# A four-layer vision tower: attentions 2 and 3 on half the logits, row halves in two routed layers, fills on the sync queue

**Profile.** How to read it: one execution, slowest core, us unless ns; L and a number is a source line. 1 busy time by engine, 2 the same in 40 slices (tenths; PEclk the granted TensorE clock), 3 DMA queues, 4 the chain that set the end, 5 groups by cost and what they waited for, 6 DMA issues and landing times. The chain is left out here.

```text
span 1609.6 us, 21554 instructions
## 1 busy us (share of the span) xinstructions
PE 1289.8 (80%) x7000; PEld 1013.1 (63%) x7000; DVE 673.5 (42%) x1613; ACT 430.5 (27%) x844; POOL 296.4 (18%) x363
## 2 busy tenths in 40 slices
PE   5956995489289947970989999729498799999999
PEld 4634664268289933860889999605275444459998
DVE  2452553553311144533111111156642744569991
ACT  0323441233011102420222222113413422335540
POOL 1133334441401151414000000072200000000000
PEclk8867996687589967965899999859769899999999
DMA  9233881100469811005576777211200222212221
GB/s 339 95 101 95 261 257 57 33 1 0 151 195 302 263 49 59 1 0 196 173 262 235 262 265 271 77 39 33 50 0 1 79 79 79 78 59 79 79 79 40
DMA packets 80693, 192.11 MB, mean 119 GB/s; under 512 B 16936, under 2 KB 49389, under 8 KB 74351
## 3 DMA queue, kind: packets, MB, share of 16 engines
q1 hardware_dynamic: 58078, 160.14, 31.5%
q0 software_dynamic: 9792, 20.07, 3.8%
q10 hardware_dynamic: 12752, 11.01, 2.0%
HBM read 164.78 MB, written 26.39 MB: 119 GB/s over the span
## 5 line engine op out<-in xcount | busy, mean ns | idle before, releaser
L2157 PE MATMUL ps<-kan_basis,kan_w 128*128 128x512 f32 x384 | 168.1, 601 | 8.9 <-DVE kan_basis L2137 8.9
L2165 PEld LDWEIGHTS ps<-kan_w,kan_basis 128*128 128x128 f32 x1024 | 166.4, 190 | 1.0 <-issue 1.0
L2165 PE MATMUL ps<-kan_w,kan_basis 128*128 128x192 f32 x1024 | 166.8, 326 | 0.3 <-PE ps L2165 0.3
L2137 DVE SCALAR_TENSOR_TENSOR kan_basis<-kan_knot,kan_spline 128x1024 f32<-128x1024 f32 (+1 forms) x112 | 107.3, 999 | 77.3 <-PE ps L2157 72.9
L1290 PE MATMUL ps<-m_h,m2e_w 128*128 128x128 f32 x1152 | 133.7, 277 | 7.2 <-issue 7.2
L2157 PEld LDWEIGHTS ps<-kan_basis,kan_w 128*128 128x128 f32 x384 | 74.0, 193 | 102.4 <-issue 101.9
L1290 PEld LDWEIGHTS ps<-m_h,m2e_w 128*128 128x128 f32 x1152 | 131.9, 194 | 9.3 <-issue 9.2
L1155 DVE COPY m2e_xsT<-ps 96x256 f32<-96x256 f32 x36 | 13.6, 415 | 188.6 <-PE ps L1148 188.6
L1318 ACT ACTIVATE m_h<-ps,m2e_w 128x128 f32<-128x128 f32 x144 | 41.2, 369 | 164.9 <-PE ps L1290 164.9
L246 PE MATMUL ps<-consts,xn 128*96 128x128 f32 x96 | 28.3, 403 | 58.9 <-DVE xn L210 58.9
L980 POOL DMA_INDIRECT slots_x_out<-xn,m_slots x56 | 56.4, 1006 | 79.7 <-DVE m_slots L941 63.6
(11 more groups left out here) (437 smaller groups left out, 2430.1 us busy)
## 6 DMA issues: line engine op xcount, KB each, us to landing
m2e_w<-in_e_w SPq DMA_DIRECT2D x36, 1154.0 KB, 8.1
m1e_w<-in_e_w SPq DMA_DIRECT2D x24, 672.0 KB, 7.7
m2e_w<-in_e_w SPq DMA_DIRECT2D x36, 448.0 KB, 3.9
m1e_w<-in_e_w SPq DMA_DIRECT2D x24, 576.0 KB, 8.2
kan_w<-in_kan_w SPq DMA_DIRECT2D x12, 1024.0 KB, 4.9
kan_w<-in_kan_w SPq DMA_DIRECT2D x16, 768.0 KB, 4.2
m0e_w<-in_e_w SPq DMA_DIRECT2D x32, 336.0 KB, 3.8
m0e_w<-in_e_w SPq DMA_DIRECT2D x32, 291.0 KB, 3.4
```

The source lines that it names most:

```text
L2137: dve.scalar_tensor_tensor(basis[:, b % RING, 0:n], knot[:, u, 0:n], ROUND + k, spline[:, u, 0:n], ALU.is_equal, ALU.mult).then_inc(s_basi ...
L2157: mm = pe.matmul(T.ps[:, 4 * half + j, :], w[:, i % WRING, k * HID + j * P:k * HID + (j + 1) * P], basis[:, b % RING, 0:HALF], start=start ...
L2165: mm = pe.matmul(T.ps[:, 4 * half + t, 0:D], basis[:, b % RING, c * HALF + t * P:c * HALF + (t + 1) * P], w[:, i % WRING, (2 * k + c) * D: ...
```

**Timings so far.**

- time, median of 3 runs: 1619.63 us (1612.98 to 1620.69)
- profiled execution: its time, its span: 1611.39 us, 1609.6 us
- TensorE matmul busy: 1289.8 us (80%)
- VectorE, ScalarE, GpSimd busy: 673.5, 430.5, 296.4 us
- mean granted TensorE clock: 0.856
- DMA: 192.11 MB, 119 GB/s over the span

**Task.**

```python
# attention 2: 12 heads of 16, q = k = v, causal within each sequence of 64
q = (x @ Wqkv_w.T + Wqkv_b)[..., :192].reshape(nb, ns, 12, 16).transpose(0, 2, 1, 3); k = v = q
w = einsum('bhqd,bhkd->bhqk', q, k) / sqrt(16)
w = softmax(w * mask - 1e10 * (1 - mask)); a = einsum('bhqk,bhkd->bhqd', w, v)
return a.transpose(0, 2, 1, 3).reshape(nb, ns, 192) @ Wproj_w.T + Wproj_b
# attention 3: fc1, convA, convB, gelu; then 4 heads of 24 on a grid of 16 rows x 64 columns,
# where each query sees the 5x5 keys around it, with a relative bias; then proj, fc2, residual
# routed layer 2: top 2 of 16 experts
h = gelu(x @ W1[e] + b1[e]); out = h @ W2[e] + b2[e]          # 192 -> 768 -> 192
# routed layer 3: top 2 of 32 experts
h = gelu(x @ W1[e] + b1[e]); h = gelu(h @ W2[e] + b2[e])      # 192 -> 512 -> 512
out = (h @ W3[e] + b3[e]) @ Wl[e] + bl[e]                     # -> 64 -> 192
```

**Modification.** Attention 2 keeps only logits of a token's own sequence (64 keys, twelve heads, 768 columns in place of 1,536), attention 3 walks the grid by columns, so that 128 queries (8 columns) see 192 keys (12 columns), 768 in place of 1,536. Heads lie in row groups of 32 partitions and the score products name their place in the PE array; the zeroed copies of q and k are gone. Value products and outputs of attention 2 use column halves. Two heads share a block of transposed probabilities, so v carries zeros for the other one. In routed layers 2 and 3, layer 1 contracts 128 + 64 rows: the late 64 rows of even and odd tiles lie in partitions 0 to 63 and 64 to 127, and the pair's late products alternate; biases go into the gelu, which is split in pieces of 128 columns; a tile's first weight buffers are released by the gelu. The fills move to the sync engine's queue, in the stage after. Weights are laid out to match.

```diff
@@ first stage @@
-                act.wait_ge(s_z, 1)
-                for name in ("tok_b", "consts", "a0_w"):
-                    act.wait_ge(T.loaded[name], T.landed[name])
-                for slots in (T.slots_x, T.slots_y):
-                    act.dma_start(slots..., zeros...).then_inc(T.s_cleared, 16)
                 norm.act(act)
@@ attention 1, new sync program @@
+                for slots in (T.slots_x, T.slots_y):
+                    sp.dma_start(slots..., zeros...).then_inc(T.s_cleared, 16)
@@ windowed_attention @@
-    W = 384
+    W, CHUNKS = 192, 6
-                    for b in range(12):
-                        mm = pe.transpose(T.ps[:, 4 + b // 4, ...], prob[:, t % 2, b, :], T.ident)
+                    for b in range(CHUNKS):
+                        mm = pe.transpose(T.ps[:, 4 + b // 3, ...], prob[:, t % 2, b, :], T.ident)
                 def product(t):
-                    if t:
-                        pe.wait_ge(s_a, t)
-                    pe.wait_ge(s_pT, 3 * (t + 1))
+                    if t >= 2:
+                        pe.wait_ge(s_a, t - 1)
+                    pe.wait_ge(s_pT, 2 * (t + 1))
+                    context_products(pe, t, 6 + t % 2, probT[:, t % 2, :, :]).then_inc(s_o, 1)
@@ attention1_stage (attention 2 of the text) @@
+                for g in range(3):
                     for half in range(2):
+                        pe.matmul(T.ps[:, 2 * g + half, :], T.w["a1_w"][:, 0, g * P:(g + 1) * P],
+                                  T.xT[:, 0, cols], start=True, stop=False)
...
+                for i in range(2 * NT):
+                    for c in range(2):
+                        for odd in range(2):
+                            mm = pe.matmul(T.ps[64 * odd:64 * odd + 64, 6 + i // 4 % 2, (i % 4) * DC:(i % 4 + 1) * DC],
+                                           T.xT[0:rows, c, i * SEQ:(i + 1) * SEQ],
+                                           T.w["a1_w"][0:rows, c, 3 * P + odd * DC:3 * P + (odd + 1) * DC], ...)
+        def score_products(pe, t):
+            for g in range(3):
+                for i in range(2):
+                    for j in range(4):
+                        q = qT[32 * j:32 * j + W, g, tokens]
+                        mm = pe.matmul(T.ps[64 * i:64 * i + 64, j, g * SEQ:(g + 1) * SEQ], q, q, start=True, stop=True,
+                                       tile_position=(32 * j, 64 * i))
+        def context_products(pe, t, bank, probT):
+            for pair in range(H // 2):
+                for i in range(2):
+                    mm = pe.matmul(T.ps[64 * i:64 * i + 64, bank, pair * 2 * (W + 1):(pair + 1) * 2 * (W + 1)],
+                                   probT[:, pair, i * SEQ:(i + 1) * SEQ], v[:, 2 * t + i, pair, :, :]..., ...)
@@ attention2_stage (attention 3 of the text) @@
-                    pe.matmul(T.ps[:, 6 + t % 2, 0:DC], gT[:, t * P:(t + 1) * P], T.w["a2_qkv"][:, 2 * DC:3 * DC], ...)
+                    pe.matmul(T.ps[:, bank, 0:2 * W], gT[:, k0:k0 + P], even, start=True, stop=True)
+                    pe.matmul(T.ps[0:64, bank, 2 * W:4 * W], gT[:, k0 + P:k0 + KEYS], even, start=True, stop=True)
+                    pe.matmul(T.ps[64:P, bank - 2, 0:2 * W], gT[:, k0:k0 + 64], odd, start=True, stop=True)
+                    pe.matmul(T.ps[:, bank - 2, 2 * W:4 * W], gT[:, k0 + 64:k0 + KEYS], odd, start=True, stop=True)
+        def score_products(pe, t):
+            for h in range(H):
+                mm = pe.matmul(T.ps[:, h, 0:KEYS], qT[32 * h:32 * h + W, t * P:(t + 1) * P],
+                               kT[32 * h:32 * h + W, k0:k0 + KEYS], start=True, stop=True,
+                               tile_position=(32 * h, 0))
@@ routed layers 2 and 3 @@
-                loads = [(0, load_x), (0, load_w(0, s_1))]
-                pipelined(sp, m, loads + [(1, load_w(n, s_ymm)) for n in range(1, len(weights.bufs))])
+                first = len(weights.bufs) - steps["late_weights"]
+                loads = [(0, load_x)] + [(0, load_w(n, *steps["layer1_done"])) for n in range(first)]
+                pipelined(sp, m, loads + [(1, load_w(n, s_ymm)) for n in range(first, len(weights.bufs))])
+def packed_layer1(pe, tiles, chunks, w1, w1_late, xsT, out):
+    for u in tiles:
+        for j in range(chunks):
+            pe.matmul(out(u, j), w1[:, u, j * P:(j + 1) * P], xsT[:, u, 0, :], start=starts_bank(j), stop=False)
+    for j in range(chunks):
+        for u in tiles:
+            rows = half_of(u)
+            mm = pe.matmul(out(u, j), w1_late[rows, u, j * P:(j + 1) * P], xsT[rows, u, 1, :], start=False, ...)
-                act.activation(h1[:, u, :], T.ps[:, b:b + 2, :]..., ACT.Gelu).then_inc(s_g, 1)
+                for j in range(FC):
+                    act.activation(h1[:, u, j * P:(j + 1) * P], layer1_out(u, j), ACT.Gelu,
+                                   bias=w1[:, u, F + j:F + j + 1]).then_inc(s_g, 1)
```

More of the change, by code:

```diff
@@ L382, in _, with windowed_attention @@
                 norm.dve_end()
-def windowed_attention(nc, T, name, scores, scale, bias, heads, width, v, first_key_tile, ctxs):
-    blocks = 12 // heads
-    W = 384
+def windowed_attention(nc, T, name, score_products, scale, bias, heads, width, context_products, ctxs):
+    W, CHUNKS = 192, 6
+    keys = 4 * W // heads
     with ExitStack() as ctx:
@@ L408, in score @@
                         pe.wait_ge(s_l, t)
[L409 to L412, removed]
+                    score_products(pe, t).then_inc(s_s, 1)
                 def turn(t):
@@ L502, in _ @@
                         act.wait_ge(s_o, t - 1)
[L503 to L506, removed]
+                    for q in range(2):
+                        act.wait_ge(s_t, 2 * t + q + 1)
+                        act.activation(probT[:, t % 2, 3 * q:3 * q + 3, :].rearrange("p b k -> p (b k)"),
+                                       T.ps[:, 4 + q, 0:3 * P], ACT.Copy).then_inc(s_pT, 1)
 def attention1_stage(nc, T):
@@ L531, in _ @@
                                   T.xT[0:DC, 1, cols], start=False, stop=True).then_inc(s_qmm, 1)
[L532 to L538, removed]
+                for i in range(2 * NT):
+                    if i >= 8 and i % 4 == 0:
+                        pe.wait_ge(s_v, i // 4 - 1)
+                        pe.wait_ge(s_v2, i // 4 - 1)
+                    for c in range(2):
+                        rows = DC + 1 if c == 0 else DC
+                        for odd in range(2):
+                            mm = pe.matmul(T.ps[64 * odd:64 * odd + 64, 6 + i // 4 % 2, (i % 4) * DC:(i % 4 + 1) * DC],
+                                           T.xT[0:rows, c, i * SEQ:(i + 1) * SEQ],
+                                           T.w["a1_w"][0:rows, c, 3 * P + odd * DC:3 * P + (odd + 1) * DC],
+                                           start=(c == 0), stop=(c == 1))
+                    if i % 4 == 3:
+                        mm.then_inc(s_vmm, 1)
@@ L540, in _ @@
             @block.scalar
             def _(act):
-                for b in range(4):
+                for b in range(0, 6, 2):
                     act.wait_ge(s_qmm, b + 1)
[L544 to L548, removed]
+                    act.activation(qT[:, b // 2, 0:HALF], T.ps[:, b, :], ACT.Copy).then_inc(s_q, 1)
@@ L549, in _ @@
+                act.wait_ge(s_zero, 3)
+                for n in range(4):
+                    act.wait_ge(s_vmm, n + 1)
+                    act.activation(v[0:64, 4 * n:4 * n + 4, :, 0, 0:W],
+                                   T.ps[0:64, 6 + n % 2, 0:4 * DC].rearrange("p (i h d) -> p i h d", i=4, h=H // 2),
                                    ACT.Copy).then_inc(s_v, 1)
-                act.wait_ge(s_v, NT)
+                act.wait_ge(s_v, 4)
+                act.wait_ge(s_q, 3)
             @block.vector
@@ L553, in _ @@
             def _(dve):
[L554 to L565, removed]
@@ L567, in attention1_stage @@
-        windowed_attention(nc, T, "a1", scores, float(W) ** -0.5,
-                           lambda t: T.causal3.unsqueeze(1).to_broadcast([P, 4, 384]),
-                           H, W, v, lambda t: t, ctxs)
+                dve.memset(v[:, :, :, :, :], 0.0).then_inc(s_zero, 1)
+                dve.wait_ge(s_zero, 1)
+                for odd in range(2):
+                    dve.memset(v[64 * odd:64 * odd + 64, :, :, odd, W:W + 1], 1.0).then_inc(s_zero, 1)
+                for b in range(1, 6, 2):
+                    dve.wait_ge(s_qmm, b + 1)
+                    dve.tensor_copy(qT[:, b // 2, HALF:N_TOK], T.ps[:, b, :]).then_inc(s_q2, 1)
@@ L707, in _ @@
                     dve.wait_ge(s_km, i + 1)
[L708 to L711 removed]
+                    dve.tensor_copy(kT[:, i * HALF:(i + 1) * HALF], T.ps[:, 2 + i, :]).then_inc(s_k, 1)
                 dve.wait_ge(s_one, 1)
[L714 to L716 removed]
@@ L718, in attention2_stage @@
-        windowed_attention(nc, T, "a2", scores, float(W) ** -0.5, lambda t: bias[:, kind(t), :, :],
-                           H, W, v, first_key_tile, ctxs)
+                for t in range(NT):
```

(94 more changed lines are left out.)

238 lines of the change are left out of this document (143 added, 95 removed).

**After the run.** The kernel now needs 4.7% less time.

The changed kernel takes 1543.01 us (median of 4, 1538.18 to 1544.76) where the kernel before takes 1616.31 us (4 runs): a ratio of 0.9534, 95% interval 0.951 to 0.9559, about 73 to 75 us less. The profiled execution of after took 1543.13 us, its span 1541.4 us, 68.2 us less than the span before.

The account below looks back on a forecast made before the run. The prediction took TensorE to bound both attention and both expert loops; 23 (attention 3) + 4 (attention 2) + 12 + 15 (routed layers) + 6 (fills) = 60 us off 1619.6 gave 1560 us, range 1528 to 1594.

Parts of the forecast that it names:

- TensorE bounds the attention loops: Both attention loops: TensorE runs scores, transposes and products back to back, 2.83 + 1.47 + 2.75 us in about 6.6 us.
- Attention 2: about 5 us a tile and 12 us less in the loop, 9 more ahead of it, 4 net: Attention 2: cheaper scores, transposes and half-width products save 12 us in all; query (+4) and value passes (+5) leave net 4.
- Attention 3: 3.9 us a tile, 22 us in the tiles and 5 in the tail: Attention 3's loop: tile 3.5 us, perhaps 3.9 as the softmax chain holds it; 8 x 2.7 = 22 us less, 5 more in tail.
- Ahead of the loops +9 and +4: Attention prologues: attention 2 pays +4 for query and +5 for value passes; attention 3 pays 4 us for longer value products.
- Full clock: TensorE's clock in the attention loops: a drop to the lower level appeared only in the slower case, each attention +5 us.
- Routed layers: 16 us each by halving the late passes, 12 and 15 after losses: Routed layers 2 and 3: side-by-side row halves halve 33 us of late layer-1 passes; transfers may keep some, leaving 12 and 15.
- Fills: 6 us: Kernel start: ScalarE, freed from 19.43 us of issuing, lets the first projection start some 6 us earlier.
- The way it could have ended slower: Attention and expert loops: no overlap, lower clock; no expert gain, each attention +5, weight-buffer stalls +12, about 1635 us; chance 0.03.

**Why the prediction was right in its sum, and where its steps missed.**

The forecast was 1560 us, 60 us less, in a range of 1528 to 1594; 1543 us was measured, some 73 less. **Main cause: the two attention loops became 36.3 and 27.9 us shorter.** Net of 14.0 us of longer work ahead of them that is 50.2 of the 68.2 us between the profiled spans, and with the two routed layers put back the kernel still took 1568.2 us (1559.2 to 1578.8), some 50 less than before. In attention 2's loop 19.2 of the 36.3 us come from products that run side by side in the array: they are lost when only the order of the same products is changed. The other 17.1 us remain with nothing side by side, nearly all at the loop's ends, where each step of a tile's chain works on half the logits; the other changes of that loop were not told apart from this. The routed loops gave 16.1 us, the earlier start of the first projection 5.2, and the remaining stretches together took back 3.3.

That the sum came out in its range is in part luck, as large misses cancel: attention 2 gave 27.8 us more than forecast, attention 3 4.6 less, the routed loops 10.9 less, the fills 0.8 less, and the stretches that the forecast left out took 3.3.

- *TensorE bounds the attention loops.* Right for attention 2, by experiment: with its score products in series they took 1.75 us more a tile and the period grew from 3.90 to 5.65 us, by just that. For attention 3 it is read from the trace alone, in which TensorE's records leave no gap in the steady tiles.
- *Attention 2: about 5 us a tile and 12 us less in the loop, 9 more ahead of it, 4 net.* (By these terms the net is 3.) This is the step that failed: the loop gave 36.3 us, 31.8 net of the 4.5 us ahead of it. First, the tile was mis-sized. Scores: 1.3 to 2.6 us were forecast, 1.00 measured, at half clock. Products: 1.4 to 2.7 forecast, 1.43 measured. Transposes: 0.7 forecast, 1.47 measured, as they ran at half clock. Together that is a period of 3.90 us and 21.4 us for eight tiles, in place of 12. Without the overlap of row groups the kernel took 1554.6 us, with neither row groups nor column halves side by side 1562.7 us: overlap is worth 19.7 us of the whole kernel, and 19.2 us of the loop (34.8, 46.1 and 54.0 us). Second, the sum multiplied a tile's saving by eight and put the filling and draining of the softmax pipeline at nothing; they gave the other 14.9 us. From first score to first product went from 22.0 to 9.4 us and from the last score on from 24.4 to 11.5, while every step of one tile's chain got shorter (VectorE's logits 1.76 to 0.96 us, GpSimd's subtraction 2.75 to 1.47, the exponential 1.49 to 0.84). With nothing side by side the steady period was 6.51 us, as before (6.58), and the loop still 17.1 us shorter.
- *Attention 3: 3.9 us a tile, 22 us in the tiles and 5 in the tail.* The sum was right (27.9 us), but by two errors that cancel. The period is 4.81 us: the transposes took 1.33 us where 0.7 were forecast and the products 2.53 where 1.4 were, as the loop runs at 1.2 GHz, while the scores took 0.95 for 1.4. Eight tiles so gave 14.1 us, and filling and draining 13.8. The softmax chain does not hold the tile, as the forecast supposed. That scores in four row groups overlap here too was not tested by a run.
- *Ahead of the loops +9 and +4.* 4.5 and 9.5 us were measured. In attention 2 the value products go by at 0.042 us a pass (128 passes from 313.8 to 319.1 us); their column halves alternate too. In attention 3 TensorE waits 1.95 us for both halves of the gelu, behind it the granted clock is 0.50 (577 to 581 us), and the q and k products take 6.7 us; with the wait filled by other products they took 3.5, but the kernel stayed at 1543.8 us.
- *Full clock.* The forecast priced the loops at full clock. Both run at 0.50 throughout their middle, where the kernel before climbed back to 1.00 (at about 338 us in attention 2). Neither serial scores, with TensorE's records covering all of 10 us, nor a filled gap ahead of the loop brought it back. What it is in these loops that keeps the clock down is open. No run held the loops at full clock, so what it costs was not measured.
- *Routed layers: 16 us each by halving the late passes, 12 and 15 after losses.* Right in mechanism, too large: 7.7 and 8.4 us. A late pass went from 0.11 to 0.064 us, not to half. A turn of two tiles in layer 2 became 9.70 - 8.71 = 0.99 us shorter and not 1.4; over twelve turns that is 12 us and not 16. With the same passes not alternating the kernel took 1562.7 us, 19.7 us more, and the loops ended 2.1 and 1.8 us above those of before. In layer 2 the rest was lost at the loop's start: the third run of layer 1 starts 20.67 us after the loop's first record before, and 22.17 after (470.04 - 449.37 and 434.96 - 412.79), and only from there on is the loop 9.2 us shorter. All twelve pieces of the pair's gelu stand behind the last late product, and at the start, where no second-layer products are in between, the next pair waits 2.80 us for them and then runs at the lower clock, 4.54 us where the steady runs take 2.84:

```profile
421.20 3.21 ACT L1331 ACTIVATE m_h<-ps,m1e_w 128x128 f32<-128x128 f32 x12 [9.11 <-PE ps L1282]
```

```profile
424.56 4.54 PE L1277 MATMUL ps<-m1e_xsT,m1e_w 128*128 128x128 f32 x24 [2.80 <-ACT m_h L1331]
```

  The forecast took 4 us off for transfers. The share of busy DMA fell from 0.79 to 0.72 in layer 2's loop, and behind its first load only one wait of 0.2 us on a transfer shows, so in this profile the transfers kept next to nothing. Where layer 3 lost the rest was not followed. With the routed layers as they were and the rest changed, the loops took 3.2 and 1.3 us more than before, so 2 us in such a loop are within what profiles of the same loop differ by.
- *Fills: 6 us.* 5.2 us; ScalarE no longer sits behind 19.43 us of issuing. This is read from the trace: no run moved the fills alone.
- *The way it could have ended slower*, no overlap and the lower clock, came true by half: the clock did drop, and overlap paid for it.

On overlap the Trainium skill's "TensorE: Matmul & The Clock Gate", Part 3, The mechanism, says that each 32 by 32 tile of the array can hold its own weights and work on its own slice of the output, so that tiles overlap. Its table of measured speedups gives 3.07 for four row tiles of 32 rows and 512 columns. The traces agree in kind: 2.75 times (2.75 to 1.00 us) for scores of 16 rows and 64 columns, 1.6 times (2.31 to 1.43) for column halves, 1.6 times (2.53 to 1.54) for two tiles of 64 rows. The shapes differ from the page's, and for this kernel these are what counts.

**What to carry to other kernels.**

In a loop of a few tiles with a long chain from engine to engine, count its filling and draining as terms of their own: with every step of the chain about halved, they gave 14.9 and 13.8 us here, beside 21.4 and 14.1 from eight steady tiles. Products that use few rows or half the columns of the array should have neighbours in time that lie in different groups: the same instructions in another order cost 11.6, 8.1 and 19.7 us, and without such neighbours attention 2's steady tile, with half the logits and at the lower clock, was no faster than before. When products become narrow, price them at both clock levels.

**What was not expected of the hardware.**

- The granted clock stayed at 0.50 through 30 us of attention 2's loop (323 to 353 us) and all 42.7 us of attention 3's, also where TensorE's records leave no gap: busy 4.00 of 4.00 us from 335 to 339 us in the changed kernel, and 10.00 of 10.00 us with the scores in series. A full row of "busy" is no sign of the full clock.
- The value products ahead of attention 3's loop (groups of 128-wide and 64-wide products of 48 columns) lost the full clock without a wait ahead of the fall: the granted clock was 0.97 from 582.7 to 586 us and 0.50 from 586 to 589 in the changed kernel. With the wait ahead of q and k filled it was 1.00 from 580.8 to 583, 0.74 to 585 and 0.50 from there on.
- Passes of 16 rows, 64-column weights and 64 columns took 0.057 us each in series at 1.2 GHz, where the weight loads of six 128 by 128 transposes in the same loop took 1.14 us, 0.19 each: less than a third, for half the columns and an eighth of the rows. Whether it is weight loads or products that overlap when neighbours lie in different groups, these runs do not tell.
